# Four convolution layers on 32 images: TensorE's loop body holds ten images where it held two

### What does this kernel compute?

```python
def reference(x, ...):
    # layer 0: each channel shifted by its own offset, then a 64x64 channel mix
    x = x + _L0_conv_ref(_gn(x), L0_conv_weight, L0_conv_bias, L0_conv_offsets)
    # layer 1: one 3x3 stencil on every channel
    x = x + _L1_conv_ref(_gn(x), L1_conv_K)
    # layer 2: conv3x3, bn, prelu, conv3x3, bn, plus x and a Haar edge map, resized
    x = x + _L2_conv_ref(_gn(x), L2_conv_w1, ..., L2_conv_v2)
    # layer 3: rfft2, high-pass mask, circular conv3x3 in the spectrum, irfft2, bias
    x = x + _L3_conv_ref(_gn(x), L3_conv_weight, L3_conv_bias)
    return x

def _gn(v, G=32, eps=1e-5):
    g = v.reshape(B_, G, C_ // G, H_, W_)
    m = jnp.mean(g, axis=(2, 3, 4), keepdims=True)
    s = jnp.var(g, axis=(2, 3, 4), keepdims=True)
    return ((g - m) / jnp.sqrt(s + eps)).reshape(v.shape)
```

### What does the change do?

TensorE's loop alone steps by ten images and holds ten copies of the body, so it makes three turns instead of fifteen. The thirty images, their order, and each image's instructions are the same. The loops of the other engines are not touched.

```diff
+PE_TURNS = 10
 ...
-            with eng.Fori(1, N - 2, 2) as i:
-                for half in range(2):
+            with eng.Fori(1, N - 2, PE_TURNS) as i:
+                for part in range(PE_TURNS):
                     eng.reg_mov(turn, i)
-                    image = Image(eng.snap(turn, min_val=1, max_val=N - 3), half)
+                    image = Image(eng.snap(turn, min_val=1, max_val=N - 1 - PE_TURNS), part)
                     iteration(eng, image, back=True, front=True)
                     head(image + 1, back=True)
```

### Where does the old version spend its time?

How to read it: one execution, slowest core, us unless ns; L and a number is a source line. 1 busy time by engine, 2 the same in 40 slices (tenths; PEclk the granted TensorE clock), 3 DMA queues, 4 the chain that set the end, 5 groups by cost and what they waited for, 6 DMA issues and landing times.

```text
span 8361.7 us, 242277 instructions
## 1 busy us (share of the span) xinstructions
PE 7915.9 (95%) x93440; PEld 4668.8 (56%) x93440; DVE 5436.3 (65%) x9877; ACT 4104.9 (49%) x8130; POOL 1969.6 (24%) x2286
## 2 busy tenths in 40 slices
PE   4999999999999999999999999999999999999996
PEld 2555555555555555555555555555555555555564
DVE  4766676666776666766666766667766666666653
ACT  2445554445554445544455544455544555444552
POOL 0222221222221222212222212222122222122221
PEclk9999999999999999999999999999999999999998
DMA  5455555655656555656555566556565555565534
GB/s 116 100 119 115 116 122 123 130 113 111 128 113 132 121 117 113 127 118 130 114 117 118 121 126 128 114 109 129 117 130 118 117 114 124 124 129 115 107 71 97
DMA packets 2001424, 983.31 MB, mean 118 GB/s; under 512 B 1966040, under 2 KB 1966793, under 8 KB 2000201
## 3 DMA queue, kind: packets, MB, share of 16 engines
q1 hardware_dynamic: 1722932, 841.36, 49.0%
q10 hardware_dynamic: 277266, 125.43, 7.3%
HBM read 544.12 MB, written 528.73 MB: 128 GB/s over the span
## 4 chain that ended last, share of the span: by engine, by line
PE 77%; DVE 9%; DMA 7%; issue 3%; ACT 2%; SPq 1%; ACTq 0%; DVEq 0%; POOL 0%; POOLq 0%
PE PS L493 33%; PE PS L639 19%; PE PS L634 11%; PE PS L539 9%; PE PS L578 5%; DMA rows<-stage 5%; DVE ST L1030 1%; DVE A L1074 1%; DVE stage L1074 1%; DMA planes<-rows 1%; DVE z L1151 1%; SPq L385 1%; DVE z L1165 1%; ACT stage L793 1%; DVE ystage L1170 1%
## 5 line engine op out<-in xcount | busy, mean ns | idle before, releaser
L639 PE MATMUL PS<-Hb,P2w 64*64 64x448 f16 x25920 | 1890.0, 342 | 6.6 <-PE PS L639 2.7
L634 PE MATMUL PS<-Y,P3w 64*64 64x448 f16 x25920 | 1820.7, 343 | 28.8 <-DMA Y<-rowsy 16.4
L539 PE MATMUL PS<-A,PKw 128*128 128x448 f16 x8640 | 1643.6, 346 | 61.9 <-issue 34.6
L493 PE MATMUL PS<-A,P1w 128*128 128x448 f16 x8064 | 1623.2, 354 | 15.9 <-DVE P1w L1103 15.9
L639 PEld LDWEIGHTS PS<-Hb,P2w 64*64 64x64 f16 x25920 | 1120.8, 105 | 596.9 <-issue 36.3
L793 ACT ACTIVATE last_tmp<-PS,PR 128x448 f32<-128x448 f32 (+1 forms) x480 | 295.1, 615 | 2215.1 <-PE PS L634 2215.1
L634 PEld LDWEIGHTS PS<-Y,P3w 64*64 64x64 f16 x25920 | 1040.6, 105 | 414.5 <-issue 130.6
L539 PEld LDWEIGHTS PS<-A,PKw 128*128 128x128 f16 x8640 | 805.2, 97 | 817.6 <-issue 69.3
L1138 DVE SCALAR_TENSOR_TENSOR X<-PS,PC,X 128x448 f32<-128x448 f32 (+1 forms) x480 | 316.6, 660 | 1413.4 <-PE PS L639 1413.4
L493 PEld LDWEIGHTS PS<-A,P1w 128*128 128x128 f16 x8064 | 752.9, 96 | 828.0 <-issue 64.8
L1030 DVE BATCH_NORM_STATS2 ST<-X 128x6 f32<-128x448 f32 (+1 forms) x1792 | 1045.9, 609 | 45.6 <-ACT X L793 26.1
(11 more groups left out here) (93 smaller groups left out, 8941.1 us busy)
## 6 DMA issues: line engine op xcount, KB each, us to landing
shifted<-stage SPq DMA_DIRECT2D x448, 232.0 KB, 4.5
planes<-rows SPq DMA_DIRECT2D x512, 203.0 KB, 3.8
moved<-shifted SPq DMA_DIRECT2D x2016, 50.8 KB, 2.2
A<-moved SPq DMA_DIRECT2D x441, 232.0 KB, 7.0
rowsy<-ystage SPq DMA_DIRECT2D x512, 199.5 KB, 3.4
X<-x SPq DMA_DIRECT2D x448, 224.0 KB, 4.2
Y<-rowsy ACTq DMA_DIRECT2D x352, 256.5 KB, 4.5
rows<-stage SPq DMA_DIRECT2D x384, 232.0 KB, 4.5
```

The costliest lines, as they stand in the source:

```text
L493: mm = nc.tensor.matmul(dst, lhs, rhs, start=opens and t == 0, stop=t == len(terms) - 1)
L539: mm = nc.tensor.matmul(bank(PS[k % CB], n * W), lhs, rhs, start=t == 0, stop=t == len(terms) - 1)
L634: mm = nc.tensor.matmul(acc, lhs, rhs, start=opens[0] and t == 0, stop=closes[0] and t == n1 - 1)
L639: mm = nc.tensor.matmul(acc, lhs, rhs, start=opens[1] and t == n1, stop=closes[1] and t == n1 + n2 - 1)
```

### What were the times without the change?

| | before |
|---|---|
| time, median of 3 | 8361.56 us |
| profiled execution's own time | 8363.84 us |
| its span | 8361.7 us |
| TensorE matmul busy | 7915.9 us (95%) |
| VectorE busy | 5436.3 us (65%) |
| ScalarE busy | 4104.9 us (49%) |
| chain that ended last | TensorE 77%, VectorE 9%, DMA 7%, issue 3% |
| granted TensorE clock, mean | 0.989 |

### What was expected?

TensorE was taken to set the pace, busy 95% of the span, with most removed gaps off the path that sets the end. 8361.6 us less 3 x 1.0 us gave 8358.6, rounded to 8358 us, range 8344 to 8367.

### Faster or slower?

New time over old: 1.0015, so close to no change.

| | before | ten images per turn |
|---|---|---|
| time, median of 20 runs | 8366.92 us | 8377.68 us |
| range | 8358.25 to 8371.15 us | 8369.86 to 8389.18 us |
| ratio, 95% interval | | 1.0015 [1.0008, 1.0022] |
| the profiled execution's own time, its span | 8363.84 us, 8361.7 us | 8380.65 us, 8378.5 us |
| TensorE matmul busy | 7915.9 us | 7935.6 us |

The change makes the kernel slower by 0.15%.

The account below looks back on a forecast made before the run.

Parts of the forecast that it names:

- Twelve gaps, 39 us, disappear from TensorE.: TensorE's stand-still before chunk 6 of layer 1 at loop jumps: twelve of fourteen go, 39 us of 45.6 us.
- Little of it lies on the path; TensorE would arrive earlier and wait longer.: At ten of fourteen jumps the chain runs through SyncE and stores; TensorE arrives 3.3 us earlier, waits 3.3 us longer.
- Three images give back about 1 us each.: Four jumps have the chain through the gap; three are removed, each giving about 1 us, 3 us in all.
- If a lowered clock of 1.7 us follows in each of twelve turns, 8382 us: Slower rival: TensorE's idle time in one piece ahead of the planes lowers the clock, 8382 us; slower by over 0.2%: 0.07.
- Nothing else is removed: the matmuls and waits per image stay.: TensorE's loop body: only the gaps go; matmuls and waits per image stay, other engines' loops stay at two images.
- The base case: Whole kernel: three removed jumps give 3 us off 8361.6, rounded to 8358 us; within 0.2%: 0.81.

### Why was the prediction wrong?

The prediction was 8358 us and 81% for a time within 0.2%. The time is 8377.68 us, 0.15% over the 8366.92 us of the kernel before: inside that band, but outside the range of 8344 to 8367 us and on the other side. Of the 19.7 us between forecast and time, 5.4 are the start: the median of three runs that the sum began from was that much under the median of twenty.

**The main cause.** Taking away twelve jumps of TensorE gave nothing (the twelve images together took 2.2 us more), and the body of ten images costs 8 to 10 us by where its instructions are fetched. Two comparisons with the changed kernel on one chip show it, with the reserves told at the end of this part; there the changed kernel took 8367.41 us and the kernel before 8354.33. With two images per turn and the jump put behind chunk 7, TensorE has the same piece of idle time there, and the time is 8359.28 us. With ten images per turn and 39 fillers per image (semaphore increments that nobody waits for), so that each pair of images is a whole number of blocks of 256 instructions, it is 8362.44 us, of which 5.4 are spent ahead of the loop (the aligned kernel). In the traces 7.5 us of the first gain and 7.7 us of the second lie in images 10, 20 and 30 alone, the images whose fetch meets a store, and between the kernel before and the changed one these three make up 8.0 us of 19.0. So of the 13 us on this chip, 8 to 10 go to the fetches, and 3 to 5 are the balance of the removed jumps and the clock. In the trace all of the loss shows as matmul time: TensorE's idle time is the same before and after, and the clock was at its lower level for 155.5 us of images 1 to 30 against 104.2.

**How a fetch costs.** TensorE's code is read in blocks of 16 KB; the kernel before has each at a fixed point of a turn, because the jump resets it. The Trainium skill, page "Runtime: NRT & Kernel Launch", section "Instruction fetch mechanics", says that the sequencer refills its instruction memory by a DMA queue of its own in 16 KiB blocks of 256 instructions, mostly hidden; the trace agrees on the size (767 packets, 12.57 MB) and on the hiding: the one wait of TensorE that is put down to issue, 3.0 us, stands at a jump and none in the straight code. What it costs is paid by another: in images 10, 20 and 30 a block is fetched 13 us after the head's start, among the stores of the split rows, one of which took 5.0 to 6.0 us instead of 3.4 us; the planes that TensorE waits for came 1.4 us later (1.9 us between the changed and the aligned kernel on the other chip). The kernel before with nothing changed but 194 fillers at its start has its block there in fifteen images, and took 8477.28 us where the kernel before took 8450.82; with 64 fillers, which put the block elsewhere, 8462.17 us. All blocks of an image move with the fillers, so this shows that the place of the code costs, and that store only as the likeliest way. The rest beyond the three images wasn't isolated, nor was it tried why one block of 16 KB holds up a store of 232 KB by 2 us.

**"Twelve gaps, 39 us, disappear from TensorE."** Right: the waits ahead of chunk 6 fell from 45.6 to 6.5 us, for the 39.1 us expected.

**"Little of it lies on the path; TensorE would arrive earlier and wait longer."** Right: TensorE's waits behind chunk 7 and elsewhere for VectorE's statistics rose from 66.9 to 110.9 us, and its idle time stayed at 250.2 us. The stores hardly sped up: in the twelve images the first planes landed 36.5 us after the head's start, 37.1 before.

**"Three images give back about 1 us each."** Not seen. The prediction saw the lowered clock as a part of the jump in four images and let it go with three of them. In the trace before it had followed seven of the fourteen jumps, and over the 8.74 us of slow matmuls it quoted the granted clock was 0.80; 0.91 is the mean of some 18 us. With the jumps gone the lowered clock came back behind chunk 7, in all twelve images: 18 matmuls took 6.13 us there against 3.62 us for the next 18, and the lowered clock lasted 54.6 us in the twelve images against 20.5 us before.

**"If a lowered clock of 1.7 us follows in each of twelve turns, 8382 us", at 7%.** This rival named the part of the mechanism that the forecast lacked, and it was given too little. That its time lies 4 us from the measured one is in part luck: the twelve images lengthened by 2.2 us together and not by 20, and most of the loss lies in other images. The difference of 34.1 us at half speed is 17 us of matmul time, 1.4 us per image. The Trainium skill, page "TensorE: Matmul & The Clock Gate", section "Terms", puts the penalty at the throttled time times one minus the clock's share, which gives the same 17 us. The time shows that it can be undone: with 14 spare matmuls in the idle piece the clock stayed at its upper level there and the kernel took 8356.88 us against 8356.96 of the kernel before on that chip (ratio 1.0005, where the changed kernel has 1.0015); with TensorE's wait moved ahead of chunk 6, so that the idle time is cut in two, it took 8352.08 us (0.9997). But as a price of the change it is smaller: with two images per turn and the jump behind chunk 7 the clock was lowered for 41.0 and 37.5 us in these twelve images, nearly as in the changed kernel, and the kernel stood at ratios of 1.0002 and 1.0005. That the jumps' waits, no longer ahead of chunk 6, gave the clock's price back there is argued and not isolated.

**"Nothing else is removed: the matmuls and waits per image stay."** This is the step that failed. The 93440 matmuls stayed in number and took 19.7 us more. The step counted instructions and not their place, and it let the matmuls keep their length whatever the idle time around them did. That TensorE's code is fetched while it runs stood on the page before, in 794 packets of 16.4 KB on the instruction queue. That the jump also returns every pair of images to the same fetch points, where the long body has five sets of them, was a difference to be named and priced, and the prediction had no term for it; it measured 8 to 10 us. The base case had none for the gathered idle time either: in the twelve images the lowered clock went from 20.5 to 54.6 us, 17 us of matmul time, and the images were no shorter for the jumps that were gone.

**What adds up.** The sum doesn't need one cause only. Against the kernel before: the place of the fetches +8 to +10 us; removed jumps and lowered clock together +3 to +5 us on that chip and about nothing on another (8357.07 against 8356.96 us with the jump behind chunk 7); together about +13 us on that chip (10.8 us by the medians of the twenty runs). Each of these differences has an interval of about 4 us to either side, so the split is rough; that the fetches carry the larger part rests on one comparison of 8.4 us (4.1 to 12.6) and one of 10 us after taking off the 5.4, in which the mean granted clock also rose from 0.9864 to 0.9873. The two causes aren't independent: filling the idle piece, with the fetches left to wander, took off about as much (ratio 1.0005), and a late store costs partly as lowered clock. How much of the fetches' share would remain at full clock stays open.

### What carries over to other kernels?

Straight code in place of a loop moves two things that no count of work shows: where an engine's idle time stands, and where its instructions are fetched. Before unrolling an engine that waits anyway behind its jump, look at what the next wait is; the idle time gathers there, and in the changed kernel one piece of 3 to 5 us cost TensorE its clock in all twelve images where three pieces did so in six. A long body isn't lost by that: with one wait moved so that the idle time is cut in two, ten images per turn took 8352.08 us against 8356.96. In code longer than a block, count its instructions per repetition: a body that isn't a whole number of blocks fetches at a different point each time (78 instructions later per pair here), and the same kernel with its code shifted by 194 instructions was 0.3% slower. A whole number alone is no cure: aligned at another place, on another chip, the ratio was still 1.0013.

### What did the runs show of the hardware?

- 194 instructions ahead of the loop, in a stretch in which TensorE waits for its inputs, changed the time of an unchanged loop by 0.32% [0.17, 0.46]. What moved is the point at which the 16 KB blocks are read; one of them came 12.6 to 13.6 us after the head's start in every second image, and a store of 232 KB beside it took 6.3 us on average, 3.9 us with 64 instructions ahead.
- Of fourteen images with pieces of 2.0 to 4.4 us ahead of chunk 6 the clock fell in seven behind it; one piece of 3.1 to 4.8 us behind chunk 7 was followed by a fall in all twelve of the changed kernel (in 10 to 12 of the twelve in the other kernels with such a piece), and never with the idle time cut down by spare matmuls to 0.4 to 2.4 us.
- A jump of TensorE back to the start of a body of two images, 24 blocks each, cost 2.0 to 4.4 us of standing still, 3.26 us on average, and about two blocks more on the instruction queue. The Trainium skill, page "Advanced Engine Details and Errata", section "Control Flow Timing", has about 108 ns for a compare-and-branch; taken with the measured 3.26 us, that leaves an estimated 3.15 us that the branch itself doesn't account for. No run shows what they are.
